# Two cross-attention blocks: four projection banks, later probability spread and context load, earlier extra columns

### What does this kernel compute?

```python
# x: 8 x 100 x 512, context: 8 x 361 x 512
def _cross_attention(q_in, kv_in, wq, bq, wk, bk, wv, bv, wo, bo, bias_k, bias_v):
    qh = (q_in @ wq + bq).reshape(b, q_len, H, K)
    kh = (kv_in @ wk + bk).reshape(b, t, H, K)
    vh = (kv_in @ wv + bv).reshape(b, t, H, K)
    kh = jnp.concatenate([kh, jnp.broadcast_to(bias_k, (b, 1, H, K))], axis=1)
    vh = jnp.concatenate([vh, jnp.broadcast_to(bias_v, (b, 1, H, K))], axis=1)
    logits = jnp.einsum('bqhk,bthk->bhqt', qh, kh) / jnp.sqrt(K)
    weights = jax.nn.softmax(logits, axis=-1)
    ctx = jnp.einsum('bhqt,bthk->bqhk', weights, vh).reshape(b, q_len, H * K)
    return ctx @ wo + bo

x = x + _cross_attention(_layer_norm(x, ...), xf_1, ...)
x = x + _cross_attention(_layer_norm(x, ...), xf_2, ...)
x = x + gelu(_layer_norm(x, ...) @ w_fc1 + b_fc1) @ w_fc2 + b_fc2
```

### Which lines change?

- Projections rotate over four banks in place of three, and the extra logits move from bank 3 to bank 4. New waits guard the shared bank.
- The spread of a batch's extra probabilities is issued one batch later; that of a group's last batch goes into the next group's projections.
- The load of the next group's second transposed context is issued at the fourth step from the end of the group, no longer with the last batch's tiles.
- The last output projection of a group now always comes after the last fold. For every group but the first, VectorE writes the first two extra columns ahead of the four residual additions. In the first group these columns are written after the logits.
- A tile's probabilities are scaled first and the extra key's column is copied after that. The low part of the value projection is written at once unless a fold follows.

```diff
--- before.py
+++ after.py
@@ -137,8 +137,10 @@
             items.append(("v", G - 1, s + 1))
         if s < now:
             items.append(("k", G, s))
-        if s < before:
+        if s < before and (s < before - 1 or now <= before):
             items.append(("o", G - 1, s))
+    if now > before > 0:
+        items.append(("o", G - 1, before - 1))
     return items
 
 
@@ -343,7 +345,7 @@
         attnT, heads_out = [hT1, hT0], qs[1]
 
         bank = [ctx.enter_context(nc.psum_tensor(f"bank{i}", [P, 512], F32)) for i in range(8)]
-        M_BANK, N_BANK, E_BANK = 5, 0, 3
+        M_BANK, N_BANK, E_BANK = 5, 0, 4
         T_BANK = [4, 5]
         U_BANK = [6, 7]
         O_BANK = [4, 5, 6, 7]
@@ -538,7 +540,7 @@
             return strip[:, at:at + n]
 
         def proj_bank(key):
-            return bank[PROJ_AT[key] % 3][:, 0:ROWS]
+            return bank[PROJ_AT[key] % 4][:, 0:ROWS]
 
         def turned_to(G, b, j, p_):
             return pT[:, b % 2, p_].rearrange("p (t n) -> p t n", t=TC)[:, :, j * tile_rows(G):(j + 1) * tile_rows(G)]
@@ -825,8 +827,12 @@
             for c in range(DC):
                 load_ctxN(0, 0, c)
             for G in range(NG + 1):
+                if G == NG:
+                    spread_p0(G - 1, NB - 1)
                 for j in range(FIRST_JOB[G], FIRST_JOB[G + 1]):
                     load_jobs(j + 1 + MS + STAGE)
+                    if 0 < G < NG and j - FIRST_JOB[G] == 2:
+                        spread_p0(G - 1, NB - 1)
                     if G < NG and j - FIRST_JOB[G] == heads(G) + 1:
                         save_e(G)
                     if G < NG and j - FIRST_JOB[G] == heads(G) + 3:
@@ -842,16 +848,18 @@
                     if G in RAW_GROUPS and i in (2 * n, 3 * n):
                         save_ctxT(NB * G + i // n)
                     if i < NB * n and i % n == n - 1:
-                        load_ctxT(NB * G + i // n + 2)
-                    if i < NB * n and i % n == n - 1:
+                        if i // n < NB - 1:
+                            load_ctxT(NB * G + i // n + 2)
                         save_p0(G, i // n)
-                    if i >= 2 and i - 2 < NB * n and (i - 2) % n == n - 1:
-                        spread_p0(G, (i - 2) // n)
+                        if i // n > 0:
+                            spread_p0(G, i // n - 1)
                     for b, c, k in sums_at(G, i):
                         if k == passes(G) - 1 and b < NB - 1:
                             load_ctxN(G, b + 1, c)
                         elif k == passes(G) - 1 and G < NG - 1:
                             load_ctxN(G + 1, 0, c)
+                    if i == group_steps(G) - 4:
+                        load_ctxT(NB * G + NB + 1)
             for F in range(NF):
                 if F == NF - 1:
                     save_k(0)
@@ -1053,8 +1061,8 @@
             def proj_bank_free(key):
 
                 n = PROJ_AT[key]
-                if n >= 3:
-                    pe.wait_ge(S.proj_done, n - 2)
+                if n >= 4:
+                    pe.wait_ge(S.proj_done, n - 3)
 
             def queries(G, h):
                 key = ("q", G, h)
@@ -1087,6 +1095,8 @@
 
                 pe.wait_ge(S.extra_ready, 4)
                 pe.wait_ge(S.proj_done, PROJ_AT["q", G, h, 0] + 1)
+                if h == 0 and G:
+                    pe.wait_ge(S.pt_lo, last_tile(G - 1))
                 for p_ in range(2):
                     mm = pe.matmul(bank[E_BANK][0:2 * MAXH, 0:ROWS].rearrange("p (b n) -> p b n", b=NB),
                                    extra_strip(G, h), q_head(p_, h),
@@ -1106,7 +1116,8 @@
                     pe.wait_ge(S.proj_done, PROJ_AT["k", G, j + 1, DC - 1] + 1)
                     if j == 0:
                         pe.wait_ge(S.proj_done, proj_after(G))
-                pe.wait_ge(S.e_put, n + 1)
+                if n >= 2:
+                    pe.wait_ge(S.e_put, n + 1)
                 first, last = tile_columns(G, b, j)
                 for c in range(DC):
                     mm = split_mms(bank[2 + n % 2][0:tile_rows(G), 2:LT + 2], [QU[:, p_, c, first:last] for p_ in range(2)],
@@ -1166,6 +1177,8 @@
                 pe.wait_ge(S.v_lo, HEAD_AT["v", G, h] + 1)
                 if h == 0:
                     pe.wait_ge(S.pt_lo, last_tile(G))
+                    if G < NG - 1:
+                        pe.wait_ge(S.e_copied, G + 2)
                 for c in range(DC):
                     mm = split_mms(bank[O_BANK[c]][:, 0:ROWS], w_cols(key, c), two(v_parts[:, v_slot(G, h)]),
                                    h == 0, last)
@@ -1796,7 +1809,9 @@
                 G = TILES[n][0]
                 size, at = tile_rows(G), n - TILE[G, 0, 0]
                 dve.wait_ge(S.e_ready, G + 1)
-                if at < 2:
+                if n < 2:
+                    dve.wait_ge(S.s_mm, n + 1)
+                elif at < 2:
                     dve.wait_ge(S.proj_mm, proj_after(G))
                 else:
                     dve.wait_ge(S.nm_ready, n - 1)
@@ -1819,13 +1834,12 @@
                 dve.wait_ge(S.rden_ready, n + 1)
                 x = prob[0:size, k, 0:LT]
                 at = n - TILE[G, 0, 0]
+                nc.vector.tensor_scalar(x, x, rden[0:size, k:k + 1], None, ALU.mult).then_inc(S.p_ready, 1)
                 if b == 0 and j == 0 and G:
                     for k_ in range(NB):
                         dve.wait_ge(S.p0_out[k_], 16 * G)
-                nc.vector.tensor_scalar(p0_col[0:size, at:at + 1], x[:, 0:1], rden[0:size, k:k + 1], None, ALU.mult)\
-                    .then_inc(S.p0_copied, 1)
-                dve.wait_ge(S.p0_copied, n + 1)
-                nc.vector.tensor_scalar(x, x, rden[0:size, k:k + 1], None, ALU.mult).then_inc(S.p_ready, 1)
+                dve.wait_ge(S.p_ready, n + 1)
+                nc.vector.tensor_copy(p0_col[0:size, at:at + 1], x[:, 0:1]).then_inc(S.p0_copied, 1)
 
             def turned_low(n):
                 G, b, j = TILES[n]
@@ -1991,8 +2005,17 @@
                         value_add(g, h)
                     if late is not None:
                         value_low(*late)
-                    late = (g, h) if kind == "v" else None
+                        late = None
+                    if kind == "v":
+                        if PROJ[G][PROJ[G].index((kind, g, h)) + 1][0] == "k":
+                            late = (g, h)
+                        else:
+                            value_low(g, h)
                     if (kind, h) == ("o", heads(G - 1) - 1):
+                        if G < NG:
+                            extra_add(G)
+                            put_extra(TILE[G, 0, 0])
+                            put_extra(TILE[G, 0, 0] + 1)
                         for c in range(DC):
                             projected(g, c)
                     if G in RAW_GROUPS and k in (3, 4) and kind != "e":
@@ -2002,12 +2025,14 @@
                     gelu_low(1)
                     break
                 first, n = TILE[G, 0, 0], NB * tiles_of(G)
-                extra_add(G)
-                put_extra(first)
-                put_extra(first + 1)
+                if G == 0:
+                    extra_add(G)
+                    put_extra(first)
                 for i in range(group_steps(G)):
                     if i < n:
                         maximum(first + i)
+                    if G == 0 and i == 0:
+                        put_extra(first + 1)
                     if i + 2 < n:
                         put_extra(first + i + 2)
                     if LAG <= i < n + LAG:
```

### Where does the old version spend its time?

One profiled execution on the slowest core, in us unless ns is written; L12 is line 12 of the kernel. 1 busy time (PEld: TensorE's weight loads), 2 busy tenths in 40 slices (PEclk: granted clock), 3 DMA queues, 4 the chain that ended last, 5 costly groups with the idle time before them and its releaser, 6 DMA issues.

```text
span 2391.0 us, 34442 instructions
## 1 busy us (share of the span) xinstructions
PE 2166.7 (91%) x11876; PEld 2011.8 (84%) x11876; DVE 1339.5 (56%) x3230; ACT 1119.7 (47%) x2520; POOL 842.3 (35%) x770
## 2 busy tenths in 40 slices
PE   6989989888898988989898898989899989888999
PEld 4878889887888988888898888889899978877899
DVE  5636457464654745555475554637544567768441
ACT  4433345444334543344444343444455576657464
POOL 4133252432426224241523415143266611122255
PEclk8999999999999999999999999999999999999899
DMA  4744434365453434536343363633344466665233
GB/s 150 183 107 109 125 97 102 85 177 134 118 122 86 121 94 119 123 101 141 98 113 93 96 145 89 150 96 99 93 133 125 125 175 183 178 171 137 83 114 118
DMA packets 231410, 293.32 MB, mean 123 GB/s; under 512 B 112456, under 2 KB 157640, under 8 KB 231240
## 3 DMA queue, kind: packets, MB, share of 16 engines
q1 hardware_dynamic: 231240, 291.14, 46.2%
HBM read 258.84 MB, written 28.95 MB: 120 GB/s over the span
## 4 chain that ended last, share of the span: by engine, by line
PE 68%; DVE 9%; DMA 9%; ACT 9%; issue 4%; SPq 1%; POOL 1%; ACTq 0%; DVEq 0%; POOLq 0%
PE bank L1019 63%; DMA ctxN_raw<-in_ctx 5%; DVE QU L1718 2%; PE bank L1125 2%; ACT mring L1425 2%; ACT QU L1425 2%; DMA k<-k_parts 2%; DVE tmp L1848 1%; DMA stage<-in_wk 1%; PE bank L1091 1%; ACT prob L1541 1%; PE bank L1294 1%; DVE ctxT L1718 1%; DVE prob L1904 1%; DVE lnb L1760 1%
## 5 line engine op out<-in xcount | busy, mean ns | idle before, releaser
L931 POOL TENSOR_TENSOR mring<-stage,mring 128x512 fp32r<-128x512 f32 x389 | 522.5, 1348 | 397.6 <-ACT mring L1425 385.7
L1019 PE MATMUL bank<-pT,ctxN 128*128 128x500 f32 (+3 forms) x2304 | 494.5, 367 | 52.1 <-DVE ctxN L1718 33.3
L1019 PE MATMUL bank<-ctxT,QU 128*125 128x362 f32 (+1 forms) x2496 | 463.5, 337 | 37.3 <-DVE bank L1803 30.8
L1019 PEld LDWEIGHTS bank<-pT,ctxN 128*128 128x128 f32 (+1 forms) x2304 | 392.5, 200 | 103.8 <-DVE ctxN L1718 37.4
L1718 DVE TENSOR_TENSOR QU<-bank,QU 128x400 fp32r<-128x400 f32 (+2 forms) x512 | 280.8, 570 | 343.1 <-ACT QU L1425 342.7
L1019 PEld LDWEIGHTS bank<-ctxT,QU 128*125 128x125 f32 (+1 forms) x2496 | 425.5, 189 | 50.4 <-issue 35.7
L976 POOL TENSOR_TENSOR ctxN<-ctxN_raw,ctxN 128x384 fp32r<-128x384 f32 x144 | 145.5, 1021 | 583.6 <-ACT ctxN L1425 583.6
L1019 PE MATMUL bank<-hT,mring 128*128 128x400 f32 x1656 | 326.9, 349 | 10.9 <-ACT hT L1425 6.4
L1425 ACT ACTIVATE QU<-bank 128x400 fp32r<-128x400 f32 (+2 forms) x512 | 243.1, 497 | 187.7 <-PE bank L1019 185.7
L1019 PEld LDWEIGHTS bank<-hT,mring 128*128 128x128 f32 x1656 | 305.0, 190 | 20.0 <-issue 7.1
L1425 ACT ACTIVATE pT<-bank 128x375 fp32r<-128x375 f32 (+2 forms) x336 | 152.2, 453 | 239.4 <-PE bank L1125 214.8
(11 more groups left out here) (110 smaller groups left out, 2737.0 us busy)
## 6 DMA issues: line engine op xcount, KB each, us to landing
ctxT<-c_parts SPq DMA_DIRECT2D x96, 724.0 KB, 5.6
ctxN_raw<-in_ctx SPq DMA_DIRECT2D x192, 192.0 KB, 4.4
k<-k_parts SPq DMA_DIRECT2D x96, 181.0 KB, 3.6
stage<-in_wq SPq DMA_DIRECT2D x64, 256.0 KB, 2.5
stage<-in_wk SPq DMA_DIRECT2D x64, 256.0 KB, 2.6
stage<-in_wv SPq DMA_DIRECT2D x64, 256.0 KB, 2.6
stage<-in_wo SPq DMA_DIRECT2D x64, 256.0 KB, 2.6
stage<-in_fa SPq DMA_DIRECT2D x64, 256.0 KB, 2.6
```

The costliest lines, as they stand in the source:

```text
L931: nc.gpsimd.tensor_tensor(lo, src, f32(hi), ALU.subtract).then_inc(S.w_ready, 1)
L1019: mm = pe.matmul(dst, parts_l[a], parts_r[b], start=first and k == 0, stop=last and k == len(order) - 1)
```

### How fast was the old version?

| | before |
|---|---|
| time, median of 3 | 2390.76 us (2388.98 to 2396.07) |
| profiled execution, its time / its span | 2392.78 us / 2391.0 us |
| granted TensorE clock, mean | 0.964 |
| PE busy | 2166.7 us (91%) |
| PE weight loads busy | 2011.8 us (84%) |
| VectorE busy | 1339.5 us (56%) |
| ScalarE busy | 1119.7 us (47%) |
| GpSimd busy | 842.3 us (35%) |
| DMA traffic | 293.32 MB, mean 123 GB/s |

### What was predicted before the run?

The prediction took TensorE, busy 91% of the span, to set the time where the change acts. Its terms, 66 + 26 + 21 + 3 = 116 us, taken from 2391 us gave 2275 us, range 2258 to 2303 us.

### Did it help?

New time over old: 0.9571, so faster.

The changed kernel takes 2290.66 us (median of 4, 2289.28 to 2291.09) against 2393.41 us for the kernel before on the same chips: ratio 0.9571, 95% interval 0.9553 to 0.959, 103 us less. The forecast was 2275 us with a range of 2258 to 2303 us.

What follows compares the result with a forecast made beforehand.

Steps and rivals of the forecast that it cites:

- The prediction's premise: Where the change acts, TensorE, busy 91% of the span, sets the time; only its idle time, together with new waits, counts.
- Folds: Last third of a fold waits for the first chunk's bank; a fourth bank takes off 66 of 71.4 us.
- Start of a group: First logits wait for the extra column; writing it during the last output projection saves 21 of 23.5 us, group 0 perhaps 3.
- End of a group: Last batch's context chunks lie behind a large load and a queue wait; moving both behind them saves 26 of 33.3 us.
- The terms at 0: Reordered normalisation, last value parts and moved extra bank lie off the path: 0 us.
- The forecast way to the other side: Late probability spread, context load or weight loads lengthen twelve group boundaries some 11 us each: about 2410 us; slower 0.04.

### Why was the prediction right in sum, short in one term and wrong in another?

The change saved 103 us, 2290.66 against 2393.41 us, and the main cause is the fourth projection bank: by itself it took the kernel from 2391.17 to 2311.5 us, 80 us less. The prediction's premise, that only TensorE's idle time is there to win, did not hold: of the 103.5 us by which the span fell, 75.9 were idle and 27.6 busy time.

- **Folds, forecast 66 us: right cause, too small.** The prediction said that the last part of a fold (it says a third; the three of twelve matmuls are a quarter, the fourth chunk) waits for the first chunk's bank, which is behind a weight conversion on ScalarE, and that a fourth bank ends this. With four banks alone the idle time before fold matmuls fell from 67.9 to 0.4 us. The term was mis-sized because it counted idle time alone: an interrupted fold also has more busy time than one in one piece, and the folds' busy time fell from 169.3 to 150.4 us. The clock was not the reason in the stretches looked at: it was 1.00 from 298 to 336 us before and from 284 to 312 us with four banks alone. A head's period went from 8.08 us to 6.57 us in the changed kernel, 1.5 us for a wait of 1.27 us. Against that, 10.8 us came back as waits of value projections. The one at 171.94 us of the changed kernel came after a weight conversion had waited 2.81 us for its transfer. In all the part gave 80 us.
- **Start of a group, forecast 21 + 3 us: right in its waits, in part by luck in its time.** The prediction said that the first logits wait for the extra column, which follows the residual additions. The column written ahead of them, with the rest as before, took 24.5 us off, and the waits before the logits fell from 30.8 to 6.1 us. But TensorE's busy time fell by 6.8 us too, and its whole idle time only by 16.1 us, as other waits grew; what the term left out happened to cancel.
- **End of a group, forecast 26 us: wrong.** With the queue order changed alone the time fell by 5.1 us (interval 0 to 9), and the waits for the last batch's context chunks from 33.3 to 27.1 us; TensorE's idle time as a whole did not fall, since other waits rose. The step that failed is "The last batch's context chunks lie behind a large transposed context load, and one is issued only after a wait for the probability rows". Both were true as an order of issue, but neither was what set the landing. The scattered store of the probability rows held the chunks: 2.0 KB that leave as single numbers. In the trace before, the chunk that TensorE stood 4.13 us for was issued 0.5 us behind this store, ahead of the queue's wait that ended at 267.50 us, and ScalarE got it 8.9 us later:

```profile
258.31 0.28 SPq L712 DMA_DIRECT2D p_rows<-p_col  x1
...
258.81 2.71 SPq L705 DMA_DIRECT2D ctxN_raw<-in_ctx  x2
...
267.69 0.52 ACT L1425 ACTIVATE ctxN<-ctxN_raw 128x384 fp32r<-128x384 f32 x1 [5.53 <-DMA ctxN_raw<-in_ctx]
```

The large load did not fill the DMA engines then: their busy share was 0.09 from 266 to 267 us and 0.00 from 267 to 268 us. The transfer that waits for the store could be issued only at 267.50 us; over all 48 such waits the queue lost 321.8 us, 6.7 us each. The change leaves this store ahead of the chunks. With it put behind them the changed kernel took 2223.04 us, 67.6 us less, and these waits were 0; with the spread put behind and the store left ahead, 27.0 us of waits stayed; with the large load put back ahead and the store behind, 2.7 us. The store took the queue's wait for the last probability copy along, by which the second chunk goes out some 0.8 us sooner after the sum that frees its buffer. But the third chunk goes out at the same point of the group in both kernels, and took 6.3 us with the store ahead and at most 2.9 us with it behind. How the store holds the chunks was not measured, and no run stored the same rows in one piece, so that its scattered form is what counts is not shown. The Trainium skill, page "DMA: Bandwidth & Descriptors", section "Queues, rings and completion order", says that each DMA engine consumes the descriptors of a ring in order; the trace agrees in so far as a chunk issued 0.97 us after the store took 6.5 us to land.

- **Why such waits cost more than their idle time.** After 4.10 us of standing, TensorE ran at a granted clock of 0.50 for the next 6 us. Moving the store behind the chunks therefore gave back 29.5 us of busy time (2139.1 to 2109.6 us) besides 36.5 us of idle time (148.4 to 111.9 us).
- **The terms at 0** (the reordered normalisation, the last value parts) were not run by themselves. The three parts alone give 109 us, the whole change 103 us, so no gain from them shows.
- **The forecast way to the other side** was a late spread or late context load after the move. It did not come: the spread's landing grew from 4.4 to 7.4 us (medians), but the value projections that use it waited for it nowhere.

So the sum of 116 us came near the measured 103 us by luck: two errors of opposite sign met, 14 us too little for the folds and 21 us too much for the end of the group. The other 6 us are what the whole change saves less than its three parts one by one.

### What carries over to other kernels?

Idle time before a matmul group is not the whole price of a stall, nor is it sure to be won: with each of the three parts alone TensorE's busy time fell too (by 22.0, 6.8 and 9.9 us), and other waits grew. Compare the period with and without the stall and the whole idle time, and look at the granted clock behind the longer ones. When a transfer lands late, list all that was issued ahead of it, and do not leave out a small store because a large load stands beside it. Move one of them at a time, since the order of issue alone doesn't show which one holds the rest.

### What did the hardware show that was not expected?

- A stand of 4.10 us was followed by 6 us at a granted clock of 0.50; after one of 2.60 us the stretch of 6.10 us behind it had 0.72 on average, with 1.00 in its first 1.1 us and 0.50 from 251.1 to 254.0 us. Waits of 1.3 us, every 8 us, left it at 1.00.
- A store of 2.0 KB in single numbers kept the queue that waited for it 6.7 us on average, while a load of 724 KB landed in 5.6 us (median).
